# Moving a group's norm power across stage boundaries, and reordering clears and bias in two attention stages

## The edit

The last group's power is taken out of the stage that makes the statistics, at seven places, and is GpSimd's first instruction in the next stage. VectorE waits for it before it scales the fourth group. In the two attentions GpSimd waits, before it clears the first stack, until all four groups are scaled; and the bias is added in eight pieces of two tiles, five of them behind the parts of batches 3 to 7 and three at the end.

```diff
+def last_power(nc, m, power):
+    tiles = slice((GROUPS - 1) * GT, GROUPS * GT)
+    nc.gpsimd.tensor_tensor(m.rstd[:, tiles], m.ve[:, tiles], m.mhalf[:, tiles], ALU.pow).then_inc(power, 1)
-def normed_group(nc, m, g, normed):
+def normed_group(nc, dve, m, g, power, normed):
+    if g == GROUPS - 1:
+        dve.wait_ge(power, 1)
     for t in range(g * GT, (g + 1) * GT):
...
# state_space, GpSimd
-                    for g in range(2 * half, 2 * half + 2):
+                    for g in range(2 * half, min(2 * half + 2, GROUPS - 1)):
                         group_power(nc, pool, m, g, s["ss_stats"], s["ss_power"])
...
# lora_ffn, GpSimd (long_conv, batch_attention alike at their start; long_conv, experts alike at their end)
+                last_power(nc, m, k["lp"])
                 nc.gpsimd.iota(order[:], [[-1, EXP]], base=EXP, channel_multiplier=0,
...
-                for g in range(GROUPS):
+                for g in range(GROUPS - 1):
                     group_power(nc, pool, m, g, k["stats"], k["power"])
...
# attention, VectorE
                 def add(b):
                     dve.wait_ge(k["out"], b + 1)
-                    dve.wait_ge(k["bias"], 1)
+                    dve.wait_ge(k["bias"], b + 1)
...
# attention, GpSimd
+                last_power(nc, m, k["lp"])
+                pool.wait_ge(k["xn"], GROUPS)
                 clear_stack(0)
                 nc.gpsimd.memset(zero[:], 0.0).then_inc(k["zero"], 1)
...
                 split_parts(2)
-                nc.gpsimd.tensor_tensor(m.x[:], m.x[:], a.bo[:].rearrange("p (a d) -> p a d", a=1)
-                                        .to_broadcast([P, TILES, DIM]), ALU.add).then_inc(k["bias"], 1)
+                def add_bias(b):
+                    nc.gpsimd.tensor_tensor(m.x[:, KT * b:KT * (b + 1), :], m.x[:, KT * b:KT * (b + 1), :],
+                                            a.bo[:].rearrange("p (a d) -> p a d", a=1).to_broadcast([P, KT, DIM]), ALU.add)\
+                        .then_inc(k["bias"], 1)
                 for b in range(3, BATCH):
                     split_parts(b)
-                for g in range(GROUPS):
+                    add_bias(b - 3)
+                for b in range(BATCH - 3, BATCH):
+                    add_bias(b)
+                for g in range(GROUPS - 1):
                     group_power(nc, pool, m, g, k["stats"], k["power"])
```

More of the change, by code:

```diff
@@ L706, in lora_ffn @@
         h = sb("h", [P, 2, FT, BANK])
-        k = sems(nc, own, "xn xtp xt order g lc dc lt st hot ht dt hp h o x stats power", f"{name}_")
+        k = sems(nc, own, "lp xn xtp xt order g lc dc lt st hot ht dt hp h o x stats power", f"{name}_")
         ps = m.ps
@@ L813, in _ @@
                 for g in range(GROUPS):
-                    normed_group(nc, m, g, k["xn"])
+                    normed_group(nc, dve, m, g, k["lp"], k["xn"])
                 dve.wait_ge(k["lt"], 1)
@@ L885, in long_conv @@
         k = sems(nc, own, "lc_zero lc_fz lc_flip lc_bp lc_back lc_ud lc_hp lc_hc lc_yp lc_y lc_tp lc_tc lc_st lc_stats lc_pow lc_shift "
-                          "lc_xn lc_gain lc_beta lc_x lc_xstats lc_xpow lc_normed")
+                          "lc_xn lc_gain lc_beta lc_x lc_xstats lc_xpow lc_normed lc_lp")
         ps = m.ps
@@ L896, in _ @@
             def _(pool):
+                last_power(nc, m, k["lc_lp"])
                 nc.gpsimd.memset(flip[:], 0.0).then_inc(k["lc_zero"], 1)
@@ L969, in _ @@
                 for g in range(GROUPS):
-                    normed_group(nc, m, g, k["lc_normed"])
+                    normed_group(nc, dve, m, g, k["lc_lp"], k["lc_normed"])
                 nc.vector.memset(back[:, TILES:, :], 0.0).then_inc(k["lc_fz"], 1)
@@ L1076, in attention @@
         o_heads, ont, on = spare[:, 0:2 * SEQ], spare[:, 2 * SEQ:3 * SEQ], m.xn[:, 6:6 + KT, :]
-        k = sems(nc, own, "xn xtp xt stats power qp qe kp ke vp ve rot full p0 p1 rest p2 put0 put1 got0 got1 got2 zero vz bias sq mx ms0 ms1 "
+        k = sems(nc, own, "lp xn xtp xt stats power qp qe kp ke vp ve rot full p0 p1 rest p2 put0 put1 got0 got1 got2 zero vz bias sq mx ms0 ms1 "
                           "mtp0 mtp1 mc0 mc1 maxed0 maxed1 clear st ex pv oc to rs nm tu tc out xa", f"{name}_")
@@ L1571, in batch_attention @@
         y = m.xn
-        k = sems(nc, own, "xn xtp xt qp kp qe ke kb xc sc vp ve mx nb ex rc nr tp tc pv oe pr st pw sh nn yt rs", f"{name}_")
+        k = sems(nc, own, "lp xn xtp xt qp kp qe ke kb xc sc vp ve mx nb ex rc nr tp tc pv oe pr st pw sh nn yt rs", f"{name}_")
         ps = m.ps
```

## The program it belongs to

```python
x = x + _L0_attn_a_ref(_layernorm(x), ...)   # state space
x = x + _L0_ffn_ref(_layernorm(x), ...)      # routed low-rank feed-forward ("f1")
x = x + _L0_attn_b_ref(_layernorm(x), ...)   # long convolution ("lc")
x = x + _L0_ffn_ref(_layernorm(x), ...)      # "f2"
x = x + _L1_attn_a_ref(_layernorm(x), ...)   # attention, 16 heads, rotary ("at1")
x = x + _L1_ffn_ref(_layernorm(x), ...)      # attention over the batch and experts ("ba1", "ex1")
x = x + _L1_attn_b_ref(_layernorm(x), ...)   # attention, masked ("at2")
x = x + _L1_ffn_ref(_layernorm(x), ...)      # "ba2", "ex2"

def _layernorm(x, axis=-1, eps=1e-05):
    m = jnp.mean(x, axis=axis, keepdims=True)
    v = jnp.var(x, axis=axis, keepdims=True)
    return (x - m) / jnp.sqrt(v + eps)
```

## Where the time went without the edit

| | |
|---|---|
| median of 3 runs | 1312.33 us (1311.75 to 1315.57) |
| the profiled execution's own time | 1312.78 us |
| its span in the trace | 1311.5 us |
| TensorE busy | 943.8 us (72%) |
| VectorE busy | 799.5 us (61%) |
| GpSimd busy | 470.1 us (36%) |
| ScalarE busy | 463.4 us (35%) |
| powers of groups (L288) | 44 of them, 45.6 us busy |

### One profiled run, no edit

One profiled execution on the slowest core, in us unless ns is written; L12 is line 12 of the kernel. 1 busy time (PEld: TensorE's weight loads), 2 busy tenths in 40 slices (PEclk: granted clock), 3 DMA queues, 4 the chain that ended last, 5 costly groups with the idle time before them and its releaser, 6 DMA issues. The chain is left out here.

```text
span 1311.5 us, 17633 instructions
## 1 busy us (share of the span) xinstructions
PE 943.8 (72%) x6018; PEld 568.1 (43%) x6018; DVE 799.5 (61%) x1682; ACT 463.4 (35%) x884; POOL 470.1 (36%) x378
## 2 busy tenths in 40 slices
PE   1956678666678839558888795893368888796793
PEld 1312224122336615435555354781245565354782
DVE  4189964999633461677776576336556665576434
ACT  3243323333121233015556584120024445484120
POOL 3146650566421340474420202673612110202572
PEclk9989999899989969759999798897579999899798
DMA  5042001320081000153431301111342430001122
GB/s 208 2 161 80 16 1 49 129 73 7 0 219 38 2 0 0 43 144 80 105 96 23 129 1 33 39 51 38 85 122 68 117 84 18 1 1 33 35 52 73
DMA packets 66942, 80.63 MB, mean 61 GB/s; under 512 B 5344, under 2 KB 57544, under 8 KB 64168
## 3 DMA queue, kind: packets, MB, share of 16 engines
q1 hardware_dynamic: 63912, 73.47, 19.2%
q0 software_dynamic: 2944, 6.04, 1.7%
HBM read 60.05 MB, written 19.01 MB: 60 GB/s over the span
## 5 line engine op out<-in xcount | busy, mean ns | idle before, releaser
L1326 DVE TENSOR_REDUCE at_max<-psum 128x4 f32<-128x1024 f32 (+1 forms) x128 | 147.1, 1162 | 105.4 <-PE psum L1139 105.3
L458 POOL TENSOR_TENSOR h_state<-h_state,c_rows 128x1024 f32<-128x1024 f32 x64 | 150.5, 2352 | 139.2 <-DVE h_state L516 139.2
L569 PE MATMUL psum<-h_state,ident 128*128 128x512 f32 x256 | 129.9, 632 | 68.0 <-POOL h_state L458 67.9
L288 POOL TENSOR_TENSOR ln_rstd<-ln_var_eps,minus_half 128x4 f32<-128x4 f32 x44 | 45.6, 1038 | 339.3 <-DVE ln_var_eps L281 339.3
L1431 ACT ACTIVATE at_e<-psum 128x1024 f32<-128x1024 f32 (+1 forms) x128 | 122.8, 960 | 110.6 <-PE psum L1166 109.8
L516 DVE TENSOR_TENSOR_SCAN h_state<-psum,h_state 128x1024 f32<-128x1024 f32 x64 | 146.6, 2290 | 6.6
L686 ACT ACTIVATE psum<-delta,pack_early 128x1020 f32<-128x1020 f32 x64 | 71.4, 1115 | 153.7 <-DVE h_state L516 153.2
L569 PEld LDWEIGHTS psum<-h_state,ident 128*128 128x128 f32 x256 | 44.6, 194 | 143.9 <-POOL h_state L458 106.7
L1139 PE MATMUL psum<-at_k_stack,at_q_stack 96*128 96x256 bf16 (+1 forms) x512 | 86.2, 288 | 5.5 <-DMA at_k_stack<-at_k_parts 5.5
L1166 PE MATMUL psum<-at_q_stack,at_k_stack 128*128 128x256 bf16 (+1 forms) x512 | 81.4, 271 | 7.4 <-DVE at_max L1326 7.4
L1180 PE MATMUL psum<-at_e,at_v 128*32 128x256 f32 (+1 forms) x1024 | 78.4, 380 | 0.4 <-ACT at_v L1446 0.3
(11 more groups left out here) (311 smaller groups left out, 1959.8 us busy)
## 6 DMA issues: line engine op xcount, KB each, us to landing
c_rows<-c_rows_scratch SPq DMA_DIRECT2D x32, 512.0 KB, 3.9
at_k_parts<-at_qk_parts SPq DMA_DIRECT2D x48, 192.0 KB, 6.7
at_q_stack<-at_q_parts SPq DMA_DIRECT2D x48, 192.0 KB
at_k_stack<-at_k_parts SPq DMA_DIRECT2D x16, 576.0 KB
toeplitz<-kernel_scratch SPq DMA_DIRECT2D x8, 1024.0 KB, 11.0
e_w<-in_m_w_dram SPq DMA_DIRECT2D x2, 2048.0 KB, 10.0
at_q_parts<-at_qk_parts SPq DMA_DIRECT2D x16, 192.0 KB, 4.2
pack_late<-in_late_dram SPq DMA_DIRECT2D x1, 2807.0 KB, 11.8
```

The source lines that it names most:

```text
L458: nc.gpsimd.tensor_tensor(hs[:, unit % SLOTS, :], hs[:, unit % SLOTS, :], cs[:, row % ROWS_AHEAD, :], ALU.mult).then_inc(s["ss_hc"], 1)
L569: ins = nc.tensor.matmul(ps[:, 4 + 2 * c + q, :], m.ident[:], hs[:, unit % SLOTS, q * BANK:(q + 1) * BANK], start=False, stop=False, skip_ ...
L1326: nc.vector.tensor_reduce(mx[:, i, GS * j:GS * j + GS], slot_heads(("sq", s, i))[:, :, 0:key_end[i]], AX.X, ALU.max).then_inc(k["mx"], 1)
```

## Expected

Where the change acts no engine is full; the short power ahead of the barrier holds up everyone. Savings of 6.3 + 2 + 3.4 + 3.5 - 0.7 = 14.5 us gave 1297.8 us, range 1292 to 1306 us.

## Timing with the edit

Change in run time: -1.3%.

The changed kernel takes 1297.08 us (median of 4 runs, 1292.85 to 1298.12) against 1312.76 us before (4 runs): ratio 0.9872, 95% interval 0.9842 to 0.9901. Predicted were 1297.8 us.

A forecast was written before the change was run, and what follows sets the result against it.

The forecast's parts named there:

- Six ordinary boundaries: Stage ends: with the last power behind the barrier about 0.4 us of barrier stays, 1.05 us saved at each, 6.3 us.
- The boundary into the second attention: VectorE shows 5.22 us there; whether this wait shrinks with the power or can start earlier was open, 2 us taken.
- Clears behind the scalings: Starts of both attentions: scalings get 2.68 us back, but GpSimd clears later; about 1.7 us per attention, 3.4 us together.
- The bias: First attention: moved behind the next split in eight pieces, about 3.5 us gained; pieces hitting a split, minus 0.7 us.
- The rival, the power holding up the scaling for its 1.01 us: Every boundary: cancels the 6.3 us; with late clears and bias stalls about 1316 us; slower by over 0.3% had chance 0.02.

## Review

### Why the prediction was right, and which of its terms was not

The main cause of the gain is the seven stage boundaries. Before, VectorE waited 13.9 us in sum between its last statistics and its next scaling; after, 3.4 us. That is 10.5 us of the 15.7 us measured, and with the powers moved alone the kernel took 1301.97 us against 1311.45 us, 9.5 us less. The second cause is the later clears, 1307.71 us against 1311.45 us alone, 3.7 us. With both, and the bias as before, the kernel took 1295.12 us against 1310.78 us: the whole gain.

- **Six ordinary boundaries, forecast 6.3 us: right.** Each wait fell from 1.44 to 0.33 us, 6.7 us in all.
- **The boundary into the second attention, forecast 2 us and said to be open: too small.** The wait fell by 3.8 us. GpSimd takes 4.1 us from its last instruction in that stage to its first in the next, with or without the change. Moving the last power starts this stretch at the third group's power instead of the fourth's, and the 3.80 us between the two (913.53 and 917.33 us before) come off. With one more power moved, the wait fell to 0.32 us.
- **Clears behind the scalings, forecast 3.4 us: right in mechanism, too small by the rows.** The 16 scalings went from 6.9 to 4.2 us in both attentions, and GpSimd's first arithmetic came 2.4 and 2.1 us sooner behind the first scaling, where 1.7 us each were forecast. With the clears moved alone, TensorE's first weighted-score product came 3.3 us sooner behind the first scaling in the first attention and 2.8 us in the second. The product waits for a transfer that stands behind the transfers of GpSimd's parts, which is how an earlier start of GpSimd can arrive there; this chain was read from the rows, not tried. That the clears would then end last on GpSimd's side was right in the first attention.
- **The bias, forecast 3.5 us less 0.7 us for its pieces: the step that failed.** In the first attention the old addition held up one of the four small VectorE operations that split the first row maxima (4.42 us instead of 0.18 us), and the prediction took this stall as time that TensorE would get back by moving the addition. Two things were missed. Once the split ends earlier, TensorE's next product waits for the transfer of the split maxima, which stands in its queue behind transfers of GpSimd's parts: with the bias moved alone the split ended 5.8 us earlier and the product 2.6 us, after a wait of 4.19 us for that transfer; the kernel gained 0.14%, 1 to 2 us. And the stall hung on a coincidence of order. With the clears moved alone it stayed (4.42 us, at the split's last operation); with the powers moved alone the old addition began at 37.20 us behind the first scaling, as the split ended at 37.27 us, and the stall was gone; with powers and clears moved it began at 33.45 us, as the split ended at 33.53 us, and with the bias put back the kernel was no slower (ratio 0.9865 against 0.9872). On top of the other two parts, moving the bias is worth zero within what can be measured. The pieces took 0.72 us each where 0.56 us were forecast, and cost nothing that can be measured: one addition in the new place gave 0.9889.
- **The rival, the power holding up the scaling for its 1.01 us: refuted.** The 16 scalings take 4.19 us with the power beside them and without it.

So the total came out right to 0.7 us by luck, because errors cancelled. By the rows the boundaries gave 10.5 us where 8.3 us were forecast, and the starts of the two attentions 7.5 us (the first product came 4.95 and 2.5 us sooner) where 6.2 us were forecast, 3.4 us for the clears and 2.8 us for the bias; none of it came from moving the bias. That is about 18 us by the rows against 14.5 us forecast. The rest of the kernel, put at nothing in the prediction, gave some of it back: the span of the profiled execution fell by 16.2 us, and in the stage behind the state space TensorE alone took 2.4 us more, at a granted clock of 0.92 instead of 0.95.

The stalls agree in part with a rule of the Trainium skill (SBUF — State Buffer, section "SBUF: two separate sides"): VectorE and GpSimd share a pair of ports as an exclusive lock; where a VectorE instruction needs this pair, whichever engine starts first holds it for its whole instruction, and the other blocks. The clears against the scalings (6.9 against 4.2 us) and the bias against the split (4.42 against 0.18 us) show it. The power does not: by that rule, if the scaling needs the pair beside the power as it does beside the clears, it would have held up each first scaling by about its 1.01 us, an estimate from its length, and the row shows 4.19 us as before; there the measurement decides.

What is left open: the change's runs lie between 1292.85 and 1298.12 us, so parts under some 3 us are told apart by rows, not by medians. Powers alone and clears alone sum to 13.2 us, and both together gave 15.7 us; the intervals (6.3 to 13.5 us and 2.4 to 7.2 us) leave room for that. The rows of the first attention show no interaction: its first product came 1.6 us sooner with the powers alone and 3.3 us with the clears alone, and 4.8 us with both. Whether issuing the transfer of the maxima ahead of the transfers of the third batch's parts would free the 2 to 7 us that TensorE waits for it was not tried.

### What to carry to other kernels

A short instruction that stands last ahead of a barrier cost every engine its length and a handover here, 1.1 us for a power of 1.01 us; if its result is first needed some way into the next stage, move it behind the barrier, and look for the engine whose way to the barrier is longest, since that one is worth the most. A stall in the trace is worth what the next releaser leaves of it, so follow the chain to the transfer behind the stalled operation, and to what stands ahead of that transfer in its queue, before booking its length. A stall by another engine that only happens to run then can vanish by any shift of a few tenths of a microsecond, and must not be added to the gain of the change that shifts it.

### What the runs showed of the hardware

- GpSimd's power on 128 x 4 elements runs for 1.01 us beside VectorE's scalings without slowing them (16 in 4.19 us), while clears of 128 x 2048 elements of 1.80 us hold them up (6.87 us for 16 beside two).
- GpSimd's next instruction behind the end of the first experts stage came 4.09 to 4.12 us after its last one in six traces (before, after, powers alone, bias alone, bias put back, bias in one piece), where four ordinary boundaries of the kernel before show 0.31 to 0.33 us behind the last power.
- The stage behind the state space took 57.39 to 60.62 us over the eight traces, for the same 232 products, with granted clocks of 0.96 to 0.92 of full speed. In the changed kernel eight products took 5.40 us against 3.70 us before, at first at a granted clock of 0.50 to 0.52 against 1.00, though both stretches began after the same wait of 0.78 us.
